# Other chunks for five row-scaling slices on VectorE, and another chunk for a table load on ScalarE

## The edit

The slices 0 to 4 stood in chunks 3, 4, 4, 4 and 5; now they stand in chunks 2, 2, 3, 5 and 6. ScalarE is told to load the table of the reciprocal root in chunk 4, after its work on the second convolution's sign, in every pass that has both a `rou` and a `con` pair. Nothing else differs.

```diff
@@ ScalarE @@
                     if rou and c == 3:
                         act.wait_ge(s_sh, rou.n + 1)
                         A(expo[:], shifted[:], ACT.Exp).then_inc(s_ex, 1)
+                    if rou and con and c == 4:
+                        act.preload_act_table(ACT.Abs_reciprocal_sqrt)
                     if rou and c == 6:
                         wait(act, s_sl, (rou.n + 1) * SLICES)
@@ VectorE @@
                     if rou and c >= 2:
                         route(rou, {2: 0, 3: 2, 4: 5, 5: 8, 6: 11}[c])
-                    if rou and c == 5:
-                        scale_rows(rou, 4)
+                    if rou and c >= 5:
+                        scale_rows(rou, c - 2)
...
                     if rou and c >= 3:
                         route(rou, {3: 3, 4: 6, 5: 9, 6: 12}[c])
-                    if rou and c == 4:
-                        scale_rows(rou, 1)
...
                     if rou and c >= 2:
                         route(rou, {2: 1, 3: 4, 4: 7, 5: 10, 6: 13}[c])
-                    if rou and c in (3, 4):
-                        scale_rows(rou, 0 if c == 3 else 2)
-                    if rou and c == 4:
-                        scale_rows(rou, 3)
+                    if rou and c == 2:
+                        scale_rows(rou, 0)
+                        scale_rows(rou, 1)
+                    if rou and c == 3:
+                        scale_rows(rou, 2)
```

## What the kernel has to compute

```python
x = x + conv_block(layernorm_over_channels(x))      # sign(x) * sign(w3) 3x3, sign(x) * sign(w_pw) 1x1, batch norms, RPReLUs
t = to_tokens(x)                                    # 100352 tokens of 64 channels
h = layernorm(t)                                    # (t - mean) / sqrt(var + eps)
idx = argmax(softmax(h @ gate_w + gate_b)); prb = probs[idx]
pos = running count of tokens of the same expert;   kept = pos < capacity
y = relu(h[expert] @ w1 + b1) @ w2 + b2             # per expert
t = t + y * prb * kept
```

## Where the time went without the edit

| | |
|---|---|
| time, median of 3 runs | 1794.47 us (1794.18 to 1803.57) |
| the profiled execution's own time | 1788.05 us |
| its span | 1786.1 us |
| TensorE (PE) busy | 1555.6 us, 87% |
| VectorE (DVE) busy | 1466.2 us, 82% |
| ScalarE (ACT) busy | 1235.2 us, 69% |
| GpSimd (POOL) busy | 1051.2 us, 59% |
| mean granted TensorE clock | 0.924 of full |
| slices of row scaling on VectorE (75 in the stretch 60 to 920 us) | 62.0 us, 842 ns each |

### One profiled run, no edit

How to read it: one execution, slowest core, us unless ns; L and a number is a source line. 1 busy time by engine, 2 the same in 40 slices (tenths; PEclk the granted TensorE clock), 3 DMA queues, 4 the chain that set the end, 5 groups by cost and what they waited for, 6 DMA issues and landing times.

```text
span 1786.1 us, 39937 instructions
## 1 busy us (share of the span) xinstructions
PE 1555.6 (87%) x10341; PEld 842.5 (47%) x10341; DVE 1466.2 (82%) x3641; ACT 1235.2 (69%) x4066; POOL 1051.2 (59%) x1052
## 2 busy tenths in 40 slices
PE   7998898988989889888640799999999999999994
PEld 2343444433444334444330455556666666666662
DVE  4589879888898888988871488889999999999995
ACT  4888877787877788776640577776666676767661
POOL 3115655766667656676667266666565665656652
PEclk9999989899999899997855799999999999999996
DMA  9346866766447853444422877788999999998995
GB/s 252 79 108 152 183 162 140 186 146 171 137 119 173 149 149 114 111 120 113 119 77 77 256 198 197 200 235 252 289 288 306 311 308 297 306 309 280 298 303 207
DMA packets 302218, 351.75 MB, mean 197 GB/s; under 512 B 48452, under 2 KB 252452, under 8 KB 295940
## 3 DMA queue, kind: packets, MB, share of 16 engines
q1 hardware_dynamic: 260644, 264.23, 53.6%
q0 software_dynamic: 41120, 85.81, 15.2%
q10 hardware_dynamic: 320, 0.33, 0.1%
HBM read 179.70 MB, written 180.01 MB: 201 GB/s over the span
## 4 chain that ended last, share of the span: by engine, by line
PE 48%; DVE 21%; issue 13%; POOL 8%; ACT 6%; DMA 2%; SPq 1%; ACTq 0%; POOLq 0%; DVEq 0%
PE bank L826 10%; PE bank L836 10%; PE bank L817 5%; POOL pairs_by_group L492 5%; PE bank L735 4%; PE bank L844 3%; DVE ROWS L1327 3%; PE bank L697 3%; PE bank L794 3%; POOL X L486 3%; PE bank L745 2%; PE bank L768 2%; DVE X L1298 1%; DVE N L1318 1%; ACT SQR L960 1%
## 5 line engine op out<-in xcount | busy, mean ns | idle before, releaser
L492 POOL DMA_INDIRECT pairs_by_group<-ROWS,idx x400 | 434.4, 1086 | 119.5 <-issue 113.5
L524 POOL DMA_INDIRECT results_by_pair<-X,PAIRNO x310 | 307.7, 993 | 219.4 <-PE bank L817 127.3
L980 ACT ACTIVATE X<-bank,X 128x256 f32<-128x256 f32 x693 | 283.3, 471 | 59.5 <-PE bank L826 59.5
L486 POOL TENSOR_TENSOR X<-Z,X 128x448 f32 (+1 forms) x112 | 139.9, 1250 | 253.6 <-DVE Z L1273 234.9
L826 PE MATMUL bank<-X 64*128 64x256 f32 x1848 | 263.3, 403 | 9.1 <-DVE X L1298 5.2
L836 PE MATMUL bank<-X 128*64 128x256 f32 x1848 | 250.6, 392 | 1.0 <-DVE X L1298 1.0
L735 PE MATMUL bank<-S,WB 128*128 128x448 bf16 x1008 | 230.7, 377 | 0.0
L973 ACT ACTIVATE X<-bank 128x256 f32<-128x256 f32 x231 | 88.6, 383 | 196.8 <-PE bank L817 196.8
L524 POOL DMA_INDIRECT results_by_pair<-S,PAIRNO x152 | 153.5, 1010 | 97.3 <-PE bank L817 70.6
L817 PE MATMUL bank<-ident,X 128*64 128x128 f32 x1848 | 153.4, 287 | 57.2 <-DMA X<-weights_by_group 56.6
L826 PEld LDWEIGHTS bank<-X 64*128 64x128 f32 x1848 | 163.2, 187 | 59.0 <-issue 47.6
(11 more groups left out here) (213 smaller groups left out, 3042.3 us busy)
## 6 DMA issues: line engine op xcount, KB each, us to landing
X<-weights_by_group SPq DMA_DIRECT2D x231, 258.5 KB
X<-pairs_by_group SPq DMA_DIRECT2D x231, 134.0 KB
pairs_by_group<-PAD SPq DMA_DIRECT2D x15, 1742.0 KB
X<-in_x_dram SPq DMA_DIRECT2D x16, 1568.0 KB, 7.9
block_output<-X SPq DMA_DIRECT2D x112, 224.0 KB, 2.1
ROWS<-block_output SPq DMA_DIRECT2D x16, 1568.0 KB
Z<-results_by_pair SPq DMA_DIRECT2D x16, 1568.0 KB
out_dram<-ROWS SPq DMA_DIRECT2D x16, 1568.0 KB
```

The lines of the kernel that those rows point to most:

```text
L486: pool.tensor_tensor(X2[:, j * CW:(j + 1) * CW], Z[:, p.z(j * CW)], X[:, p.x(j * CW, CW)], ALU.add).then_inc(s_x2, 1)
L492: pool.indirect_dma_start(rows, bass.IndirectOffsetOnAxis(ap=idx[0:m, p.odd, k:k + 1], axis=0), ROWS[0:m, p.odd, k, :], None).then_inc(s_s ...
L524: pool.indirect_dma_start(done, bass.IndirectOffsetOnAxis(ap=PAIRNO[:, u, j:j + 1], axis=0), RES[u][:, j, :], None,).then_inc(s_back[u], 16)
L980: last = A(HB[:, ring % 2, q, :], hidden(q), ACT.Relu, bias=WR[:, ring, at:at + 1])
```

## Forecast, written ahead of the run

It took the image stage to be bound by turns, by VectorE and TensorE; 23 us for chunk 2 and 8 us for chunk 6 made 31 us, less a third 22 us, so 1816 us, range 1795 to 1830.

## On the chip

About level: a run takes 0.39% more time than it did.

| | before | after |
|---|---|---|
| median of 20 runs each | 1797.88 us (1794.18 to 1807.92) | 1806.60 us (1796.58 to 1817.08) |
| ratio | | 1.0039, 95% interval 1.0022 to 1.0057 |
| span of the profiled execution | 1786.1 us | 1795.5 us |

The account below looks back on a forecast made before the run.

Parts of the forecast that it names:

- the pair of slices in chunk 2: End of chunk 2, no idle time behind it: 1.54 us grows TensorE's gap before chunk 4, some 23 us over 15 pairs.
- the slice in chunk 6: Chunk 6, on the way to the variance row: a new slice of about 0.8 us costs about 8 us over ten passes.
- the moved table load: Chunk 0 to 4: already hidden in ten passes; up to 0.8 us back in four others, eaten by the new slice.
- A third vanishes in passes that wait for a scatter: Whole sum: a third of the 31 us should vanish in passes that wait for a scatter, leaving 22 us.
- Chunk 4 saves nothing: Chunk 4: TensorE sets the pace there, so taking three slices away saves nothing.
- The other side: Turn of the pass sets the pace, chunk 2 slices fill scatter waits: about 1782 us; chance of faster 0.15.

## Looking back

### Why the prediction was too high

The forecast was 1816 us, 22 us above the 1794.47 us known then, with 68% for slower and 17% for a time within half a per cent. The kernel got slower by 0.39% or 7 us, to a median of 1806.6 us. So the direction was right and the size three times too large: the outcome lies in the class that was given 17%. The sum had three terms: the pair of slices in chunk 2 at 23 us, the slice in chunk 6 at 8 us, the moved table load at nothing; a third was then taken off for passes that wait for a scatter.

**The main cause of the slowdown.** Two row-scaling slices were put at the end of chunk 2, where VectorE has no gap. With the change kept, but those two slices placed in chunk 4, the kernel took 0.9991 of the time before (0.9973 to 1.0009): the loss is gone. In all four pairs of kernels that differ only in this, the pair costs time (0.38%, 0.86%, 0.71% and 0.48%, on average 0.61% or 11 us).

**The load: this is the step that failed.** The prediction said that the load in chunk 0 was hidden in ten passes and could give at most 0.8 us in four others, to be eaten by the new slice; it entered the sum with nothing. For the kernel as it was that is right: with only the load moved early it took 1.0005 (0.9987 to 1.0024). But it was judged at the old slices. With the slices moved and the load left where it was the kernel took 1.0117 of the time before (1.0089 to 1.0145), 21 us more; with the early load 1.0039. The load gave 14 us back.

What lays the load bare is the slice in chunk 6. It delays ScalarE's last work of the pass by more than it delays the variance row, behind which the root is due. Before, in passes away from the loop's turn, ScalarE ended that work 0.84 us ahead of the row, and the root started 0.65 us behind the row, as VectorE allows. With the slice ScalarE ends 0.47 us ahead, a load of 1.28 us no longer fits in, and the root starts 0.84 us behind the row. At the turns of the loop, which holds two passes, ScalarE idles besides, for 1.4 us before and 1.4 to 1.8 us with the slices moved, and there the root started up to 2.25 us behind the row instead of up to 1.48 us. With the slice in chunk 6 and no pair in chunk 2, the early load gave 0.40% (1.0031 to 0.9991). Chunk 0 shows 0.41 us a pass of it with the pair and 0.53 us without, 6 to 8 us in all. The rest of the 14 us was not found for certain: in the two traces chunk 4 took 8.03 us with the late load and 7.40 us with the early one, because five passes out of twelve took 6.5 us or less instead of two. Whether the load does that, or the places where the halved clock happened to fall in one execution, is open. So is why the early load cost 0.38% beside the pair when chunk 6 had no slice (1.0038 to 1.0076).

**The pair in chunk 2: right in the chunk, a third of it in the total.** The prediction said that the pair, 1.54 us, would pass in full into the pass. Chunk 2 went from 8.19 to 10.01 us; in the four traces with the pair it averages 9.93 us, in the four comparable ones without it 8.33 us, so 1.60 us, or 24 us over 15 pairs of images. TensorE's gap ahead of chunk 4 did not simply grow by it, as the prediction had it: in two passes read before and after it went from 2.75 to 1.56 us and from 2.47 to 3.20 us, and new gaps came ahead of it. In the timed runs the pair costs 11 us. In the same two sets of traces chunk 4 gives 0.48 us back (8.43 to 7.95), chunk 1 0.36 us (6.15 to 5.79) and the other chunks 0.24 us together, so that 0.52 us a pass are left (56.04 to 56.56), 8 us in all. These are means over one execution of each kernel, and in both chunks they hang on the passes in which TensorE's clock was halved: chunk 1 takes 4.4 to 6.1 us at the full clock and 5.9 to 9.2 us at 0.60 to 0.79, and it was under the full clock in 19 of 48 passes without the pair and in 12 of 48 with it. Chunk 4 took over 10 us in 7 of 48 and in 3 of 48. Whether the pair makes such passes rarer or they fell so by chance was not tested.

**"A third vanishes in passes that wait for a scatter": not seen.** ScalarE does wait for scatters in chunk 2, between 240 and 800 us of the span for 11.7 us in all before and 19.9 us after (line, what ended the wait, total, times, longest):

```profile
ACT ROWS L953 <- DMA pairs_by_group<-ROWS,idx: 11.7, 9, 3.2
```

```profile
ACT ROWS L955 <- DMA pairs_by_group<-ROWS,idx: 19.9, 8, 4.9
```

But the waits swallow nothing of the pair. In passes with a wait of 3.1 or 3.2 us chunk 2 grew from 8.80 to 10.27 us; in passes without any it took 8.20 us with only the load moved and 9.67 us in the changed kernel. Both differ by 1.47 us. What is missing in the total is missing in other chunks. (A third off 31 us also leaves 21 us and not 22.)

**"Chunk 4 saves nothing": right by itself.** The prediction said that TensorE paces chunk 4, so that taking three slices away is worth nothing. With the three slices left out of the kernel before, chunk 4 took 8.26 us against 8.22: VectorE with its slices and TensorE at a clock that is partly halved behind its 2.75 us gap (0.78) need the same time. What it left out is that the halved clock can fall elsewhere. In five of twelve passes of the changed kernel TensorE waited 1.2 to 2.0 us just ahead of chunk 3 or early in it, its clock was partly halved in chunk 2 or 3 (0.76 to 0.83), and chunk 4 had TensorE's full clock and a relieved VectorE: it took 6.1 to 6.5 us instead of 7.7. In the other three traces with the pair only one or two passes out of twelve went that way, so how much of this the change brings with it is not shown.

**The chunk 6 slice: counted at 8 us.** Chunk 6 averages 9.54 us in the four traces with the slice and 9.14 us in the four without, 0.4 us or half of what was counted. In the total its step changed the time by -0.14% and -0.37% beside the early load and by +0.31% and +0.79% beside the late one. So it costs time only where it lays the load bare; why it gained 0.37% in one case is open.

**Luck.** Had the prediction stopped at the slices, its 22 us would have met the 21 us of that kernel, but not by its own sum. The pair alone cost 7 us (1.0038), the chunk 6 slice alone 6 us (1.0031), and the 8 us more that they cost together show only while the load stands late, which the prediction held for harmless.

**The other side.** The prediction named as the way to a faster kernel that the turn of the pass sets the pace and that the chunk 2 slices fill waiting time. The first half had something in it, once the chunk 6 slice was there; the second is refuted by chunk 2's 1.6 us.

### What to carry to other kernels

Judge each part of a change in the state that the other parts leave behind: a table load that was hidden stops being hidden when its neighbour on the same engine ends later, and moving it can be worth nothing alone and 0.8% beside the rest. Where two engines need the same time in a stretch, relieving one gives nothing; and where one of them is TensorE behind a gap, ask at which of its two clocks it will be working. An operation that others don't wait for belongs in a stretch where its engine has gaps by the trace (here chunk 5), and not ahead of a chain that has none. A gap counts only if nothing behind it is waited for: chunk 6 has gaps too, but a slice there delays ScalarE's last work of the pass.

### What the runs showed of the hardware

- A small VectorE operation with both inputs in on-chip memory (128x25, float32) took 0.19 us alone and 1.06 us when GpSimd's addition of 128x448 had started 0.11 us before it; it ended with the addition. By the Trainium skill, page "SBUF — State Buffer", section "SBUF: two separate sides", VectorE and GpSimd share a pair of ports that one of them holds for a whole instruction, when VectorE has two inputs there. The trace agrees.
- Every table load took 1.283 us, whether at its first use or ahead of it, and the next operation started at once where nothing else held it (load at 599.86 for 1.28 us, root at 601.16). The Trainium skill, page "ScalarE: Activation LUTs", section "What ACT_TABLE_LOAD costs", gives about 1283 ns as well, and adds some 1380 ns of drain for a switch. No such drain shows with 28 of the 33 loads of the kernel before, which started 0.02 us behind the operation ahead of them. At the first load ScalarE had idled 3.8 us, and at four turns of the loop 1.36 to 1.44 us; with the load moved away it idled at those turns too (3.64 us at one), so that idle time is not put down to the load.
- TensorE's granted clock was 0.78 over chunk 4 in one pass of the kernel before and 0.50 in the next one, with the same work and gaps of 2.75 and 2.47 us ahead of it; the chunk took 7.70 and 10.18 us. That fits the spread between runs: over the 29 executions of the kernel before that were timed beside the first experiments, the longer ones had the lower mean granted clock (correlation -0.67).
- With 3 of VectorE's operations left out of each pass, VectorE idled 4.7 us longer at each turn of the loop ((20.0 - 1.2) / 4), in idle time that the profile calls issue, and the instruction queue moved 120 packets instead of 100. Whether the fetching of instructions is the cause was not tested:

```profile
q14 instruction: 120, 0.98, 0.2%
```
